# Attention of a small decoder layer, rebuilt on blocks of 32 queries by four heads

### What does this kernel compute?

```python
scores = jnp.einsum('bhqd,bhkd->bhqk', q, k) / d ** 0.5
band = jnp.abs(idx[:, None] - idx[None, :]) <= 32
attn = jax.nn.softmax(jnp.where(band[None, None], scores, -jnp.inf), axis=-1)
out = jnp.einsum('bhqk,bhkd->bhqd', attn, v)          # cross: 77 keys, no band, / HEAD_DIM ** 0.5
...
x = _layernorm(x + attention(x) @ w_out + b_out)
x = _layernorm(x + cross_attention(x, context) @ Wo.T + bo)
x = _layernorm(x + ffn(x))                             # 8 experts, top 1
```

### What was edited?

The two attentions are written anew; the routing and the experts stay. A unit is one sequence and half of the head groups, so there are 16 units in each attention. Queries are masked by head (`qx`) rather than keys, 32 query rows by four heads fill the 128 output partitions, and a score matmul contracts over one group's 32 feature rows in fp32, for each block of 32 queries with the 64 or 96 keys of its band (77 in the second attention). The maximum comes out negated and goes into the exponential as its bias, with one ScalarE instruction for each block of queries. VectorE transposes blocks of 32x32 in place of TensorE and ScalarE. The values are spread by DMA into a block-diagonal operand `vx`, and their bias is carried through the output projection. Splitting, selecting matrices, key spreading and the row loop's PSUM transposes are gone. The second layer's weights get a buffer of their own.

```diff
+Q = 32
+NQ = S // Q
+W = 16
...
+        qx = sb("qx", [P, B, NQ, J, Q])
+        qn = sb("qn", [P, B, S])
+        kn = sb("kn", [P, B, S])
+
+        v_sb = sb("v_sb", [S, B, J, W, G])
+        vx = sb("vx", [P, B, NQ, J, W, G])
+        prob = sb("prob", [P, 2, 2, 320])
+        prob_x = sb("prob_x", [P, 2, 2, NQ, 96])
+        pt = sb("pt", [P, 4, 2 * NQ * 96])
+        mx = sb("mx", [P, 3, 2, NQ])
...
+        self_.windows = ((0, 0, 64), (64, 0, 96), (160, 32, 96), (256, 64, 64))
+        cross.windows = tuple((SK * a, 0, SK) for a in range(NQ))
+        self_.prob, cross.prob = prob, prob_x
+
+
+        self_.sums = ((1, 2, 3, 0), (4, 2, 3, 32), (0, 2, 2, 0), (7, 2, 2, 64))
+        self_.key_blocks = (1, 2, 0, 3)
+        cross.sums = tuple((i, 3, NQ, 0) for i in range(3))
+        cross.key_blocks = (0, 1, 2)
+        self_.loads_v, cross.loads_v = ((0, 32), (1, 32), (2, 32), (3, 32)), ((0, 32), (1, 32), (2, SK - 64))
...
+        def spread_head(c, queue, half, j, s):
+            for i, n in c.loads_v:
+                queue.dma_start(vx[Q * j:Q * j + n, halves(half), i, j, :, :],
+                                v_sb[Q * i:Q * i + n, halves(half), j, :, :]).then_inc(s, 16)
+
+        halves = lambda half: slice(ROWS * half, ROWS * half + ROWS)
+        pair = lambda n: 2 * (n % 3)
 
...
+            def spread_values(c):
+                for half in range(2):
+                    sp.wait_ge(c.s_v_sb, half + 1)
+                    if half == 0 and not c.masked:
+                        sp.wait_ge(self_.s_av_ps, UNITS)
+                    for j in range(J - 1 if half == 0 else J):
+                        spread_head(c, sp, half, j, c.s_vx[half])
+
+            sp.wait_ge(s_vx_zero, 2)
+            spread_values(self_)
...
+            def queries(c, half):
+                pool.wait_ge(c.s_qn, half + 1)
+                g.tensor_scalar(qx[:, halves(half), :, J - 1, :].rearrange("p b a y -> p (b a) y"),
+                                qn[:, halves(half), :].rearrange("p b (a y) -> p (b a) y", y=Q),
+                                head_mask[:, J - 1:J], 1.0, ALU.mult, ALU.mult).then_inc(c.s_qx_pool, 1)
...
-            def spread_keys(c, b, slot):
-
-                for j in range(J):
-                    last = g.tensor_scalar(c.kx[:, slot, :, j, :], c.ks[:, :, b, 0:c.n_keys],
-                                           head_mask[:, j:j + 1], 1.0, ALU.mult, ALU.mult)
-                last.then_inc(c.s_kx, 1)
...
-            def operands(c):
...
-            def transposed(c, b, half, n):
-
-                g = 2 * half + n
-                for j in range(J):
-                    last = tr(bank(PT + n)[0:c.n_keys, j * S:(j + 1) * S], c.prob[:, g * J + j, :], ident[:])
-                last.then_inc(c.s_prob_t_ps, 1)
...
+            def project_values(c, half, to_bank):
+                by_rows = c.w[2].rearrange("p (g j d) -> p j d g", g=G, j=J)
...
+            def scores(c, n):
+                b, half = divmod(n, 2)
+                if n >= 3:
+                    pe.wait_ge(c.s_prob, n - 2)
+                if n in (0, 2 * ROWS):
+                    pe.wait_ge(c.s_qx_dve, b // ROWS + 1)
+                    pe.wait_ge(c.s_qx_pool, b // ROWS + 1)
+                    pe.wait_ge(c.s_kn, b // ROWS + 1)
+                rows = [slice(Q * (2 * half + i), Q * (2 * half + i) + Q) for i in range(2)]
+                to = [bank(pair(n) + i) for i in range(2)]
+                if c.masked:
                     for i in range(2):
+                        mm(to[i][:, 0:320], same_row4[rows[i]].rearrange("p j y -> p (j y)"), band[rows[i], :],
+                           start=True, stop=False, tile_position=(rows[i].start, 0))
+                for a, (at, key, size) in enumerate(c.windows):
+                    for i in range(2):
+                        last = mm(to[i][:, at:at + size], qx[rows[i], b, a, :, :].rearrange("p j y -> p (j y)"), kn[rows[i], b, key:key + size],
+                                  start=not c.masked, stop=not c.masked or a == NQ - 1, tile_position=(rows[i].start, 0))
                 last.then_inc(c.s_scores, 1)
...
+            def values(c, n):
+                b, u = divmod(n, 2)
+                pe.wait_ge(c.s_pt, n + 1)
+                if n == 0:
+                    pe.wait_ge(c.s_vx[0], 16 * (J - 1) * len(c.loads_v))
+                    pe.wait_ge(c.s_vx_last, 16 * len(c.loads_v))
+                if n == 2 * ROWS:
+                    pe.wait_ge(c.s_vx[1], 16 * J * len(c.loads_v))
+                if u == 0 and b >= 1:
+                    pe.wait_ge(c.s_av, b)
+                size = 10 if c.masked else 3 * NQ
+                blocks_of = pt[:, n % 4, 0:2 * size * Q].rearrange("p (g k y) -> p g k y", g=2, y=Q)
+                for m, (i, (first, step, number, query)) in enumerate(zip(c.key_blocks, c.sums)):
+                    for h in range(2):
+                        o = bank(AV)[64 * h:64 * h + 64, u * S + query:u * S + query + number * Q]
+                        last = mm(o, vx[:, b, i, :, :, 2 * u + h].rearrange("p j w -> p (j w)"), blocks_of[:, h, first:first + step * (number - 1) + 1:step, :],
+                                  start=m == 0, stop=m == len(c.sums) - 1, tile_position=(0, 64 * h), skip_group_check=True)
+                last.then_inc(c.s_av_ps, 1)
+
+            def rows(c):
+                for n in range(3):
+                    scores(c, n)
+                for n in range(UNITS):
+                    if n + 3 < UNITS:
+                        scores(c, n + 3)
+                    values(c, n)
+
...
+                for n in range(UNITS):
+                    act.wait_ge(c.s_mx, n + 1)
+                    if n >= 2:
+                        act.wait_ge(c.s_pt, n - 1)
+                    for i in range(2):
+                        for a, (at, _, size) in enumerate(c.windows):
+                            o = c.prob[:, n % 2, i, at:at + size] if c.masked else c.prob[:, n % 2, i, a, 0:size]
+                            last = nc.scalar.activation(o, bank(pair(n) + i)[:, at:at + size], ACT.Exp, bias=mx[:, n % 3, i, a:a + 1])
...
+            def keys(c, half, from_bank):
+                dve.wait_ge(c.s_k_ps, half + 1)
                 n = c.n_keys
...
+                v.tensor_scalar(kn[:, halves(half), 0:n], bank(from_bank)[:, 0:ROWS * n].rearrange("p (b s) -> p b s", b=ROWS),
+                                bias_cols[:, 2 * c.at + 1:2 * c.at + 2], None, ALU.add).then_inc(c.s_kn, 1)
+
+            def queries(c, half):
+                dve.wait_ge(c.s_qn, half + 1)
+                for j in range(3):
+                    last = v.tensor_scalar(qx[:, halves(half), :, j, :].rearrange("p b a y -> p (b a) y"),
+                                           qn[:, halves(half), :].rearrange("p b (a y) -> p (b a) y", y=Q),
+                                           head_mask[:, j:j + 1], None, ALU.mult)
+                last.then_inc(c.s_qx_dve, 1)
...
+            def maxima(c, n):
+                dve.wait_ge(c.s_scores, n + 1)
+                both = ps[:, pair(n):pair(n) + 2, :]
+                m = mx[:, n % 3]
+                if c.masked:
+                    v.tensor_reduce(m[:, :, 1:3], both[:, :, 64:256].rearrange("p g (a k) -> p g a k", a=2), AX.X, ALU.max, negate=True)
+                    v.tensor_reduce(m[:, :, 0:4:3], both.rearrange("p g (a k) -> p g a k", a=2)[:, :, :, 0:64], AX.X, ALU.max, negate=True).then_inc(c.s_mx, 1)
+                else:
+                    v.tensor_reduce(m, both[:, :, 0:NQ * SK].rearrange("p g (a k) -> p g a k", a=NQ), AX.X, ALU.max, negate=True).then_inc(c.s_mx, 1)
+
+            def keys_first(c, n):
+                dve.wait_ge(c.s_prob, n + 1)
+                if n >= 4:
+                    dve.wait_ge(c.s_av_ps, n - 3)
+                size = 2 * 320 if c.masked else 2 * NQ * 96
+                of = c.prob[:, n % 2].rearrange("p g k -> p (g k)") if c.masked else c.prob[:, n % 2].rearrange("p g a k -> p (g a k)")
+                v.transpose(pt[:, n % 4, 0:size], of).then_inc(c.s_pt, 1)
+
+            def read_values(c, b):
+                dve.wait_ge(c.s_av_ps, 2 * b + 2)
+                v.tensor_copy(av_all[:, b].rearrange("p u s -> p (u s)"), bank(AV)[:, 0:2 * S]).then_inc(c.s_av, 1)
+
+            def rows(c):
+                maxima(c, 0)
+                if c.masked:
+                    output_bias(c, SPARE)
+                maxima(c, 1)
+                for n in range(UNITS):
+                    if n + 2 < UNITS:
+                        maxima(c, n + 2)
+                    if n >= 2 and n % 2 == 0:
+                        read_values(c, n // 2 - 1)
+                    keys_first(c, n)
+                read_values(c, B - 1)
```

More of the change, by code:

```diff
@@ L63, in build @@
         bank = lambda i: ps[:, i, :]
-        PT, AV = 4, 6
+        AV, SPARE = 6, 7
+        UNITS = 2 * B
         ident = sb("ident", [P, P])
-        ident_bf = sb("ident_bf", [P, P], BF16)
         ones = sb("ones", [P, P])
```

(214 more changed lines are left out.)

496 lines of the change are left out of this document (131 added, 365 removed).

### What did one profiled run look like?

The page is one execution under the profiler, slowest core; times in us unless marked ns, Lnnn a source line. Parts: engine busy times, 40 slices in busy tenths (PEclk is TensorE's granted clock), DMA queues, the critical chain, the costliest instruction groups (busy, mean ns, idle before and its releaser), DMA issues.

```text
span 225.0 us, 4349 instructions
## 1 busy us (share of the span) xinstructions
PE 187.4 (83%) x1474; PEld 139.0 (62%) x1481; DVE 141.8 (63%) x328; ACT 108.7 (48%) x210; POOL 97.4 (43%) x163
## 2 busy tenths in 40 slices
PE   7599879999999999959999999998710569999930
PEld 6558545555556677736666666676600559999920
DVE  7148699888885269776535678547450107989950
ACT  2154368888888523636445588621120035655510
POOL 7003866666604011099135552203027400688882
PEclk9999999999999999995555899999755588999985
DMA  6880000000000000000000009208201160000100
GB/s 151 215 198 0 0 3 0 4 1 0 0 0 1 3 0 0 3 0 0 0 3 0 0 1 290 81 0 276 99 1 47 47 180 0 12 29 20 30 11 0
DMA packets 10769, 9.62 MB, mean 43 GB/s; under 512 B 1511, under 2 KB 8304, under 8 KB 10755
## 3 DMA queue, kind: packets, MB, share of 16 engines
q1 hardware_dynamic: 9248, 7.85, 12.7%
q0 software_dynamic: 736, 1.06, 1.6%
q10 hardware_dynamic: 771, 0.51, 1.0%
HBM read 7.37 MB, written 2.51 MB: 44 GB/s over the span
## 4 chain that ended last, share of the span: by engine, by line
PE 63%; POOL 14%; DVE 8%; issue 6%; DMA 5%; ACT 2%; SPq 0%; POOLq 0%; ACTq 0%; DVEq 0%
PE ps L528 16%; PE ps L536 11%; PE ps L519 8%; POOL out L443 7%; PE ps L508 5%; POOL rstd L448 4%; PE ps L548 3%; PE ps L472 3%; POOL slots L437 3%; DMA x<-in_x 3%; PE ps L521 2%; PE ps L610 2%; DVE prob L894 2%; DVE mx L889 2%; PE ps L555 2%
## 5 line engine op out<-in xcount | busy, mean ns | idle before, releaser
L386 POOL TENSOR_SCALAR kx<-ks_all,head_mask 128x512 fp32r<-128x512 f32 (+1 forms) x64 | 37.7, 607 | 32.0 <-DVE ks_all L296 15.7
L528 PE MATMUL ps<-ident,prob 128*128 128x128 f32 (+1 forms) x256 | 45.9, 310 | 0.9 <-ACT prob_t L748 0.7
L748 ACT ACTIVATE prob_t<-ps 128x512 f32<-128x512 f32 (+1 forms) x64 | 37.0, 588 | 13.3 <-PE ps L528 12.5
L894 DVE TENSOR_TENSOR prob<-ps,mx 128x1024 f32<-128x1024 f32 (+1 forms) x32 | 32.4, 1012 | 15.8 <-PE ps L528 15.6
L528 PEld LDWEIGHTS ps<-ident,prob 128*128 128x128 f32 (+1 forms) x256 | 33.7, 163 | 10.2 <-issue 7.5
L889 DVE TENSOR_REDUCE mx<-ps 128x8 f32<-128x1024 f32 (+1 forms) x32 | 32.3, 1009 | 6.1 <-PE ps L521 3.8
L762 ACT ACTIVATE prob<-prob 128x1024 f32<-128x1024 f32 (+1 forms) x32 | 28.4, 887 | 14.8 <-DVE prob L894 14.6
L519 PE MATMUL ps<-kx,qs 128*128 128x512 f32 (+1 forms) x64 | 25.8, 482 | 4.5 <-POOL qs L351 1.5
L536 PE MATMUL ps<-prob_t,v_row 128*32 128x128 f32 (+1 forms) x512 | 29.5, 309 | 0.0
L637 PE MATMUL ps<-ones 128*128 128x128 f32 x68 | 13.1, 369 | 13.5 <-issue 12.5
L842 ACT ACTIVATE prob_t<-ps,b_cur 128x128 f32<-128x128 f32 x60 | 17.3, 368 | 12.1 <-PE ps L710 12.1
(11 more groups left out here) (139 smaller groups left out, 259.2 us busy)
## 6 DMA issues: line engine op xcount, KB each, us to landing
av_all<-in_L_ffn_w SPq DMA_DIRECT2D x1, 2048.0 KB, 9.0
slots<-pad SPq DMA_DIRECT2D x1, 975.0 KB, 7.7
qs_all<-slots SPq DMA_DIRECT2D x1, 520.0 KB, 4.4
x<-in_x SPq DMA_DIRECT2D x2, 256.0 KB, 5.7
b_all<-in_L_ffn_b SPq DMA_DIRECT2D x1, 512.0 KB, 3.5
context<-in_ctx ACTq DMA_DIRECT2D x1, 308.0 KB
qs_all<-slots SPq DMA_DIRECT2D x1, 260.0 KB, 3.0
out<-qs_all POOLq DMA_INDIRECT x15, 2.3
```

What stands on the lines that cost most here:

```text
L386: last = g.tensor_scalar(c.kx[:, slot, :, j, :], c.ks[:, :, b, 0:c.n_keys], head_mask[:, j:j + 1], 1.0, ALU.mult, ALU.mult)
L528: last = tr(bank(PT + n)[0:c.n_keys, j * S:(j + 1) * S], c.prob[:, g * J + j, :], ident[:])
L748: copy = lambda o, i: nc.scalar.activation(o, i, ACT.Copy)
L894: v.tensor_tensor(o, sc, m.unsqueeze(3).broadcast_to([S, 2, J, c.n_keys]), ALU.subtract).then_inc(c.s_shifted, 1)
```

### How fast was the old version?

| | before |
|---|---|
| time, median of 3 runs | 215.99 us (214.9 to 222.95) |
| the three timed runs | 215.99, 222.95 and 214.9 us |
| span of the profiled execution (no time of its own is listed) | 225.0 us |
| TensorE busy | 187.4 us (83%) |
| VectorE busy | 141.8 us (63%) |
| ScalarE busy | 108.7 us (48%) |
| GpSimd busy | 97.4 us (43%) |
| chain that ended last | TensorE 63%, GpSimd 14%, VectorE 8%, issue 6%, DMA 5%, ScalarE 2% |

### Faster or slower?

The kernel now needs 3.2% more time.

The changed kernel takes 222.07 us (median of 4 executions, 221.41 to 224.53), the kernel before 216.22 us beside it: a ratio of 1.032, 95% interval 1.024 to 1.040. The prediction was 190 us, 172 to 213.

A forecast was written before the change was run, and what follows sets the result against it. The prediction took TensorE to bound the kernel where the change acts. From 216 us it took 14 for the loops, 10 for the first operands and 3 for the second attention's operands: 189, said as 190 us, range 172 to 213.

The forecast's parts named there:

- a unit about 2.4 us: Both attention loops, 16 units each: three engines near 2.2 us and handovers among them give about 2.4 us a unit.
- a loop 38 us: Each attention loop: 16 units of about 2.4 us take 38 us, 7 us less than before.
- TensorE's part: Each unit of the attention loops: sixteen short matmuls, with only a tile's neighbour to overlap, taken as 2.3 us.
- ScalarE's (2.0 to 2.3 us): Each unit: eight exponentials of 64 to 96 columns, from 0.29 us per 128-column activation, estimated at 2.0 to 2.3 us.
- VectorE's (near 2.0 us): Each unit: reducing scores 0.80 us, transposing 0.7 to 0.9 us, a copy every other unit; near 2.0 us.
- sixteen matmuls at 0.06 us: TensorE in each unit: sixteen short matmuls remain, 0.06 us each by the four-way column tiles (29.5 us/512).
- the strongest way to the other side: Both loops: clock falls to 1.2 GHz, loads don't overlap, unit 4 us, kernel about 240 us; slower by over 2%: 0.14.
- 7 us off a second loop of 45.6 us: Second attention's row loop, 45.6 us in the first profile, was to become 38 us, 7 us less.
- the 14 us forecast for both: Both attention loops together: 7 us less in each, 14 us of the kernel's total gain.
- Making the first operands: Stage where the first operands are made: shrinks from 19.3 us to about 9, a gain of 10 us.
- the stage between the attentions: Operands of the second attention lose their selecting step: a gain of 3 us.
- Routing and experts: Routing and experts, which the change leaves as they were: forecast to keep their time.

### Why was the prediction wrong?

**Main cause.** The change makes both attention loops run at half of TensorE's clock. In the changed kernel the granted clock is 0.52 and 0.50 in the two loops, TensorE is busy 40.5 of 41.4 us and 44.5 of 45.0 us, and one unit (a sequence and eight heads) takes 3.27 and 3.41 us. With the same attention work and full-array matmuls of no use added, ahead of the loops and two in each unit, the clock stayed at 1.00, units took 2.56 us and 2.40 us, and the kernel took 199.7 us in place of 222.07 us, 7.3% under the 216 us of the kernel before. The added work can only cost time, so at least 22.4 us are the clock's.

**What the clock follows here.** The waits ahead of the loops don't decide it alone: with these filled by useless matmuls the clock still fell inside both loops, some 6 and 9 us later, and the kernel took 212.87 us. What the loops issue made more of a difference. With the scores and the band contracted over 128 rows in place of 32 (which leaves out the separation of the head groups) and the same number of matmuls, loads and columns, the clock stayed at 1.00 in both loops. With four full-array matmuls added to each unit and nothing ahead, it stayed at 1.00 in the first. In the second loop the fall came with a wait as well: in the changed kernel the clock fell as TensorE came out of a wait of 2.27 us, and with the four added matmuls it fell during a wait of 3.68 us and stayed at 0.51 for some 28 us of the loop. But with the scores over 128 rows the same wait of 2.27 us left it at 1.00. The profile's busy share didn't tell this: TensorE was busy 98% of the first loop at 0.52. Which property of the matmuls made the difference stays open.

**The step that failed.** The prediction gave a unit about 2.4 us from three engines near 2.2 us, and a loop 38 us. The step that failed is TensorE's part of that, 2.3 us: it held only at 1.00 of the clock, and the loops ran at half of it, where a unit took 3.27 and 3.41 us. With the waits ahead of the loops filled, TensorE's part measured 2.18 us in the units that still ran at 1.00; ScalarE's (2.0 to 2.3 us) measured 1.83 us in the changed kernel, VectorE's (near 2.0 us) 0.80 + 0.97 us and half of a 0.42 us copy. That TensorE's size came out is partly luck: the prediction counted sixteen matmuls at 0.06 us, under 1 us, and took 2.3 us without further working, whereas the trace row behind the 0.06 us counts parts of fp32 matmuls, two to each (a unit's 8 score matmuls are 16 records), of which a unit of self-attention has 32, besides the band. The half clock was named as the strongest way to the other side, with weight loads that don't overlap, 4 us a unit and 240 us. The clock came as named; the loads of neighbouring row tiles did overlap (0.100 us each at half clock, where routing's loads one after another took about 0.22 us), and the kernel took 222.07 us.

**A second error: the base of the second loop.** The prediction took 7 us off a second loop of 45.6 us. That row was from an execution in which this loop ran at 0.74 of the clock; a second trace of the same kernel shows it at 36.5 us and 0.95, so that 38 us was no gain at all. With the clock held by the added matmuls, cross-attention from its first exponential to the second layer norm took 47.9 us against 46.7 us before, and self-attention 51.6 us against 55.4 us. An estimate without the two added matmuls a unit, 16 x 0.37 = 5.9 us in each, is 42.0 and 45.7 us, gains of about 5 and 10 us: not 7 in each, but near the 14 us forecast for both.

**What was right.** Making the first operands took 9.0 us in place of 19.3, as forecast, and the whole stage up to the first exponential shrank from 29.3 to 17.0 us, a gain of 12.3 us where 10 were forecast; the stage between the attentions from 15.4 to 12.4 us, the 3 us forecast. Routing and experts were said to keep their time and took 1.7 us more (70.9 us for 69.2). Most of this is the clock again: the weight loads of routing's sixteen matmuls took 3.54 us at 0.50, where the second trace of the kernel before shows 2.02 us at 1.00. The values' spreading by 49 small DMAs from the sync queue and 7 from GpSimd's, never priced, shows in none of TensorE's waits in the loops: its first values waited 0.64 us, for VectorE's transposes.

**Not the number of weight loads alone.** With the scores contracted over 128 rows the clock stayed at 1.00, but 16 weight loads one after another took 1.73 us a unit, 0.108 us each, and a unit of self-attention took 3.22 us. That kernel took 60.4 us from the first exponential of self-attention to the first layer norm, where the changed kernel took 60.9 us, and gained in cross-attention (52.8 us for 61.6 us); in all it took 214.56 us. Row tiles at 1.00 took 0.93 us for the same 16 loads. So single loads set the pace in that kernel, but the changed kernel, whose loads ran in pairs, lost its time to the clock, and with it the loads slowed as well (0.100 us each at 0.50 for 0.058 us at 1.00).

### What carries over to other kernels?

Price a matmul stage at both clock levels, weight loads included, when a change puts many small or row-tiled matmuls where full-array ones ran, and read the granted clock of the stage before reading its busy share. Here a unit of the same work took 3.27 us at 0.50 and 2.18 us at 1.00, and TensorE was busy 98% of the first loop at 0.52. Where a stage like this is left, a few useless full-array matmuls in each step can pay: here two in each unit and a fill ahead of the loops turned a loss of 3.2% into a gain of 7.3%. Before taking a gain off a stage, check that the row it is taken off is from an execution at the stage's usual clock.

### What did the runs show of the hardware that was not expected?

- With thirty-two-row score matmuls, two tiles side by side, TensorE was busy 40.54 of 41.40 us and the granted clock was 0.52; the same number of loads and columns over 128 rows ran at 1.00 in both loops.
- The clock came back late: with four full-array matmuls in each unit the second loop ran at 0.51 from 86 to 114 us, with TensorE busy 27.97 of 28.00 us, and then at 1.00.
- The weight loads slowed with the clock. At 1.00, loads of 128 fp32 columns one after another took 1.73 us/16 = 0.108 us each (scores over 128 rows). Routing's sixteen such loads, each with a matmul of only 8 columns behind it, took 2.02 us at 1.00 (second trace of the kernel before) and 3.54 us at 0.50 (changed kernel), 0.22 us each.
- With two row tiles in turn, loads took 0.93 us/16 = 0.058 us at 1.00 and 1.60 us/16 = 0.100 us at 0.50, about half of what they took one after another at either clock.
